# Graph attention on one core: the eight-head sum as three adds, masks for five tiles, later segment sums and a later store

**Profiler page.** One profiled execution on the slowest core, in us unless ns is written; L12 is line 12 of the kernel. 1 busy time (PEld: TensorE's weight loads), 2 busy tenths in 40 slices (PEclk: granted clock), 3 DMA queues, 4 the chain that ended last, 5 costly groups with the idle time before them and its releaser, 6 DMA issues. The chain is left out here.

```text
span 3465.4 us, 48155 instructions
## 1 busy us (share of the span) xinstructions
PE 2314.8 (67%) x12174; PEld 1725.8 (50%) x12174; DVE 2321.4 (67%) x5135; ACT 1400.1 (40%) x3837; POOL 2037.9 (59%) x1589
## 2 busy tenths in 40 slices
PE   0557655646888864877774588886544543899885
PEld 0456555533545443877764354544422222676763
DVE  3555665567999975221224799997667675888882
ACT  0223222213555530443432355553055563665662
POOL 2777777703666632756550266664188882488887
PEclk9766666657999988676765799998966665888896
DMA  2566766612444458999993243334878786778761
GB/s 59 145 179 182 197 186 177 187 55 70 113 113 113 113 126 207 256 287 272 282 272 123 68 114 111 109 109 113 212 179 199 190 202 156 192 183 191 177 153 34
DMA packets 197822, 555.00 MB, mean 160 GB/s; under 512 B 109455, under 2 KB 116848, under 8 KB 178546
## 3 DMA queue, kind: packets, MB, share of 16 engines
q1 hardware_dynamic: 105998, 490.25, 52.1%
q0 software_dynamic: 89600, 62.77, 9.2%
q10 hardware_dynamic: 2148, 1.08, 0.1%
HBM read 347.28 MB, written 211.20 MB: 161 GB/s over the span
## 5 line engine op out<-in xcount | busy, mean ns | idle before, releaser
L784 POOL DMA_INDIRECT out_rows<-aggr_out_row,aggr_index x400 | 534.4, 1336 | 375.2 <-issue 248.6
L806 DVE TENSOR_REDUCE aggr_part<-aggr_prod 125x96 f32<-125x768 f32 x400 | 584.4, 1461 | 0.1
L856 ACT ACTIVATE aggr_prod<-aggr_dst_v,aggr_alpha_c 125x96 f32<-125x96 f32 x1600 | 413.3, 341 | 398.9 <-PE aggr_dst_v L889 346.6
L454 POOL DMA_INDIRECT first_pairs<-in_x,first_index x400 | 484.3, 1211 | 134.9 <-issue 116.7
L886 PE MATMUL aggr_src_v<-all_w_heads,aggr_xT 96*125 96x384 f32 x800 | 340.1, 507 | 16.7 <-DMA aggr_xT<-pairT 16.7
L1181 POOL DMA_INDIRECT nodes_src_row<-out_rows,nodes_index x200 | 305.1, 1525 | 73.7 <-issue 55.9
L1371 POOL DMA_INDIRECT out<-edges_final,edges_index x200 | 299.1, 1496 | 77.6 <-issue 70.3
L1052 POOL DMA_INDIRECT second_row_edge<-out_rows,second_index x200 | 288.9, 1445 | 73.7 <-issue 55.9
L889 PE MATMUL aggr_dst_v<-all_w_heads,aggr_xT 96*125 96x384 f32 x800 | 327.2, 491 | 0.0
L875 PEld LDWEIGHTS aggr_sums<-aggr_part,aggr_same 125*125 125x125 f32 x800 | 118.1, 187 | 336.5 <-issue 210.5
L1192 PE MATMUL nodes_dense<-nodes_resT,all_w_bar 96*96 96x500 f32 x200 | 140.2, 873 | 201.4 <-DMA nodes_resT<-x1T 201.4
(11 more groups left out here) (227 smaller groups left out, 5413.1 us busy)
## 6 DMA issues: line engine op xcount, KB each, us to landing
aggr_xT<-pairT SPq DMA_DIRECT2D x40, 937.5 KB
norm_row<-out_rows SPq DMA_DIRECT2D x40, 840.0 KB
aggr_dst_row<-in_dst SPq DMA_DIRECT2D x40, 610.4 KB
h0T<-first_normT_node SPq DMA_DIRECT2D x20, 937.5 KB, 8.8
pairT<-first_normT_edge SPq DMA_DIRECT2D x20, 937.5 KB, 13.4
second_resT_node<-h0T SPq DMA_DIRECT2D x20, 937.5 KB
second_resT_edge<-pairT SPq DMA_DIRECT2D x20, 937.5 KB
x1T<-second_resT_node SPq DMA_DIRECT2D x20, 937.5 KB
```

Source lines behind the costliest of these rows:

```text
L454: pool.indirect_dma_start(pairs[b][:, j, :], None, A["x"], bass.IndirectOffsetOnAxis(index[b][:, j:j + 1], 0)).then_inc(gathered[b], 16)
L784: pool.indirect_dma_start(K.out[l][:, :], bass.IndirectOffsetOnAxis(index[b][:, j:j + 1], 0), out_row[b][:, j, :], None, bounds_check=N - ...
L806: nc.vector.tensor_reduce(part[q][:, :], prod[q][:, :, :].rearrange("p k f -> p f k"), AX.X, ALU.add).then_inc(part_ready, 1)
L856: last = nc.scalar.activation(prod[q][:, H + h, :], dst_v[s][0:P, h * D:(h + 1) * D], ACT.Copy, scale=alpha[b][:, H + h, j:j + 1])
```

**Timings so far.**

- median of 3 runs: 3469.97 us (3468.8 to 3480.36)
- profiled execution, its own time: 3467.2 us
- its span: 3465.4 us
- busy in 1000 to 1100 us (first aggregation): TensorE matmul, VectorE, ScalarE, GpSimd: 87.4, 99.2, 54.5, 61.1 us
- granted TensorE clock, the span / that stretch: 0.787 / 1.00 of full speed
- DMA engines' busy share in that stretch: 0.43

**Reference program.**

```python
# x [50000, 96]; src, dst [25000], sorted by dst; the kernel is a network of two GAT layers and one GIN layer
def _gat_layer(x, src, dst, W, a_src, a_dst, b):      # D = 96, H = 4 heads, self loops included
    h = (x @ W).reshape(N, H, D)
    alpha_src = jnp.einsum('nhd,hd->nh', h, a_src)
    alpha_dst = jnp.einsum('nhd,hd->nh', h, a_dst)
    e = jax.nn.leaky_relu(alpha_src[src] + alpha_dst[dst], NEG_SLOPE)
    m = jax.ops.segment_max(e, dst, num_segments=N)
    p = jnp.exp(e - m[dst])
    denom = jax.ops.segment_sum(p, dst, num_segments=N)
    alpha = p / (denom[dst] + 1e-16)
    msg = h[src] * alpha[:, :, None]
    out = jax.ops.segment_sum(msg, dst, num_segments=N)
    return out.mean(axis=1) + b
...
for l in range(L):                                    # L = 2
    out = _gat_layer(x, src, dst, W[l], att_src[l], att_dst[l], bias[l])
    out = (out - out.mean(axis=0)) / jnp.sqrt(out.var(axis=0) + EPS_BN) * gamma[l] + beta[l]
    x = jax.nn.relu(out) + x
```

**Change tried.** The reduce over eight heads becomes three adds, in place in `prod` and the last into `part`: heads 0 to 3 plus 4 to 7, then two plus two, then one plus one. In one pass of the loop VectorE does the first add for the tile before, the second for two tiles before, the third for three before. The masks are made for five tiles by one pair of operations instead of two tiles. Run sums and their copies come four tiles behind the matmuls instead of two. The sync engine stores chunk c - 2 behind the loads of chunk c, where it stored chunk c - 1 before. ScalarE's write into `prod` waits for the first add of the buffer's former tile instead of its reduce.

```diff
@@ -722,6 +722,7 @@
     V = H * D
+    LAG, MASKS = 4, ET // 2
     with Stage(nc, f"aggr{l}") as st:
         sb, pair, bank, sem, sems = st.sb, st.pair, st.bank, st.sem, st.sems
         xT = pair("xT", [D, COLS])
@@ -742,6 +743,7 @@
             sem(n) for n in ("masks_ready", "alpha_ready", "src_done", "dst_done", "src_prod", "dst_prod",
                              "part_ready", "sums_done", "out_evac"))
         pool_go, index_ready, blank, sp_go = (sem(n) for n in ("pool_go", "index_ready", "blank", "sp_go"))
+        halved, quartered = sem("halved"), sem("quartered")
         block = st.enter_context(nc.Block())
 
         @block.sync
@@ -755,14 +757,15 @@
                 wait(sp, dst_done, (c - 1) * ET)
                 sp.sem_inc(sp_go, 1)
                 sp.dma_start(xT[b][:, :], K.pairT[l][c]).then_inc(loaded[b], 16)
-                wait(sp, masks_ready, (c - 1) * (ET // 2))
+                wait(sp, masks_ready, (c - 1) * (ET // MASKS))
                 sp.sem_inc(sp_go, 1)
                 sp.dma_start(dst_row[b][:, :, :].rearrange("p j e -> p (j e)"),
                              bc(K.dst_rows[c].unsqueeze(0), [P, EDGES_C])).then_inc(row_loaded[b], 16)
-                if not first(c):
-                    store(c - 1, 1 - b)
+                if not first(c, 1):
+                    store(c - 2, b)
 
             over_chunks(sp, body)
+            store(CHUNKS - 2, 0)
             store(CHUNKS - 1, 1)
             for b in range(2):
                 sp.wait_ge(stored[b], 32 * CHUNKS // 2)
@@ -798,21 +801,33 @@
         def _(dve):
             nc.vector.memset(out_row[1][:, ET - 1, :], 0.0).then_inc(blank, 1)
 
-            def add_heads(c, b, j):
+            def halve(c, b, j):
                 q = place(b, j)
                 wait(dve, src_prod, c * ET + (j + 1))
                 wait(dve, dst_prod, c * ET + (j + 1))
+                nc.vector.tensor_tensor(prod[q][:, 0:H, :], prod[q][:, 0:H, :], prod[q][:, H:2 * H, :],
+                                        ALU.add).then_inc(halved, 1)
+
+            def quarter(c, b, j):
+                q = place(b, j)
+                wait(dve, halved, c * ET + (j + 1))
+                nc.vector.tensor_tensor(prod[q][:, 0:2, :], prod[q][:, 0:2, :], prod[q][:, 2:H, :],
+                                        ALU.add).then_inc(quartered, 1)
+
+            def last_pair(c, b, j):
+                q = place(b, j)
+                wait(dve, quartered, c * ET + (j + 1))
                 wait(dve, sums_done, c * ET + (j - 3))
-                nc.vector.tensor_reduce(part[q][:, :], prod[q][:, :, :].rearrange("p k f -> p f k"),
-                                        AX.X, ALU.add).then_inc(part_ready, 1)
+                nc.vector.tensor_tensor(part[q][:, :], prod[q][:, 0, :], prod[q][:, 1, :],
+                                        ALU.add).then_inc(part_ready, 1)
 
             def masks(c, b, j):
 
-                rows, at = dst_row[b][:, j:j + 2, :], bass.ds(c * ET + j, 2)
-                nc.vector.tensor_tensor(same[b][:, j:j + 2, :], rows,
-                                        bc(K.dst_f[:, at].unsqueeze(2), [P, 2, P]), ALU.is_equal)
-                nc.vector.tensor_tensor(carry[b][:, j:j + 2, :], rows,
-                                        bc(K.prev_last[:, at].unsqueeze(2), [P, 2, P]), ALU.is_equal).then_inc(masks_ready, 1)
+                rows, at = dst_row[b][:, j:j + MASKS, :], bass.ds(c * ET + j, MASKS)
+                nc.vector.tensor_tensor(same[b][:, j:j + MASKS, :], rows,
+                                        bc(K.dst_f[:, at].unsqueeze(2), [P, MASKS, P]), ALU.is_equal)
+                nc.vector.tensor_tensor(carry[b][:, j:j + MASKS, :], rows,
+                                        bc(K.prev_last[:, at].unsqueeze(2), [P, MASKS, P]), ALU.is_equal).then_inc(masks_ready, 1)
 
             def body(c, b, i):
                 wait(dve, src_prod, (c - 1) * ET)
@@ -825,17 +840,25 @@
                     wait(dve, part_ready, c * ET + (j - 3))
                     nc.vector.tensor_tensor(prod[q][:, 0:H, :], src_v[s][0:P, 0:V].rearrange("p (h f) -> p h f", h=H),
                                             bc(alpha[b][:, 0:H, j].unsqueeze(2), [P, H, D]), ALU.mult).then_inc(src_prod, 1)
-                    if j or not first(c):
-                        add_heads(*earlier(c, b, j, 1))
+                    if j >= 1 or not first(c):
+                        halve(*earlier(c, b, j, 1))
+                    if j >= 2 or not first(c):
+                        quarter(*earlier(c, b, j, 2))
+                    if j >= 3 or not first(c):
+                        last_pair(*earlier(c, b, j, 3))
                     if j == 0:
                         wait(dve, row_loaded[b], i * 16 + 16)
                         wait(dve, sums_done, (c - 1) * ET)
-                    if j % 2 == 0:
+                    if j % MASKS == 0:
                         masks(c, b, j)
 
             dve.wait_ge(blank, 1)
             over_chunks(dve, body)
-            add_heads(CHUNKS - 1, 1, ET - 1)
+            halve(CHUNKS - 1, 1, ET - 1)
+            for j in (ET - 2, ET - 1):
+                quarter(CHUNKS - 1, 1, j)
+            for j in (ET - 3, ET - 2, ET - 1):
+                last_pair(CHUNKS - 1, 1, j)
 
         @block.scalar
         def _(act):
@@ -851,25 +874,25 @@
                 for j in range(ET):
                     s, q = j % 2, place(b, j)
                     wait(act, dst_done, c * ET + (j + 1))
-                    wait(act, part_ready, c * ET + (j - 3))
+                    wait(act, halved, c * ET + (j - 3))
                     for h in range(H):
                         last = nc.scalar.activation(prod[q][:, H + h, :], dst_v[s][0:P, h * D:(h + 1) * D], ACT.Copy,
                                                     scale=alpha[b][:, H + h, j:j + 1])
                     last.then_inc(dst_prod, 1)
-                    if j >= 2 or not first(c):
-                        out(*earlier(c, b, j, 2), i)
+                    if j >= LAG or not first(c):
+                        out(*earlier(c, b, j, LAG), i)
 
             act.wait_ge(blank, 1)
             over_chunks(act, body)
-            for j in (ET - 2, ET - 1):
+            for j in range(ET - LAG, ET):
                 out(CHUNKS - 1, 1, j, None)
 
         @block.tensor
         def _(pe):
             def run_sums(c, b, j):
                 s, q = j % 2, place(b, j)
-                if j % 2 == 0:
-                    wait(pe, masks_ready, c * (ET // 2) + (j // 2 + 1))
+                if j % MASKS == 0:
+                    wait(pe, masks_ready, c * (ET // MASKS) + (j // MASKS + 1))
                 wait(pe, part_ready, c * ET + (j + 1))
                 wait(pe, out_evac, c * ET + (j - 1))
                 nc.tensor.matmul(sums[s][0:P, 0:D], lhsT=same[b][:, j, :], rhs=part[q][:, :], start=True, stop=False)
@@ -888,12 +911,12 @@
                     wait(pe, dst_prod, c * ET + (j - 1))
                     nc.tensor.matmul(dst_v[s][0:P, 0:V], lhsT=xT[b][:, (ET + j) * P:(ET + j + 1) * P], rhs=K.w[l][:, :],
                                      start=True, stop=True).then_inc(dst_done, 1)
-                    if j >= 2 or not first(c):
-                        run_sums(*earlier(c, b, j, 2))
+                    if j >= LAG or not first(c):
+                        run_sums(*earlier(c, b, j, LAG))
 
             pe.wait_ge(blank, 1)
             over_chunks(pe, body)
-            for j in (ET - 2, ET - 1):
+            for j in range(ET - LAG, ET):
                 run_sums(CHUNKS - 1, 1, j)
```

**Predicted.** VectorE bounds the aggregation before the change, TensorE after it at 1.91 us a tile: (2.21 - 1.91) x 400 = 120 us gained, about 8 given back for fill and drain; forecast 3360 us, range 3332 to 3405.

**Outcome.** The edit saved 4.0% of the run time.

The changed kernel takes 3333.76 us (median of 4 runs, 3319.61 to 3344.93) against 3471.59 us for the kernel before beside it: a ratio of 0.9597, 95% interval 0.9555 to 0.9638, so about 140 us less. The profiled execution took 3330.5 us, with a span of 3328.8.

What follows compares the result with a forecast made beforehand.

Steps and rivals of the forecast that it cites:

- What bounds the kernel: In the two aggregation stages before the change: VectorE has no idle time to speak of, at 2.21 us a tile.
- The price of the adds: VectorE's three adds replacing the reduce: 0.15 us plus 1.03 ns an element, so 0.54, 0.35 and 0.25, or 1.14 us.
- TensorE as the new limit: In the changed aggregation TensorE's stream without a wait takes 0.51, 0.68 and 0.68 us: 1.87 us a tile.
- seams: Chunk boundaries in TensorE's aggregation stream: with them 1.91 us a tile instead of 1.87.
- VectorE's own term: Multiply, adds and masks in the changed aggregation: 2.0 us less about 0.3 overlap plus some 0.05 waiting, about 1.75 us a tile.
- waiting on the last add: VectorE's wait on the third add of the eight-head sum in the aggregation: some 0.05 us a tile.
- The sum: Gain over both aggregations: (2.21 - 1.91) x 400 = 120 us, of which about 8 is given back.
- filling and draining: Fill and drain of the aggregation pipeline, two tiles longer after the change, give back about 8 us.
- The danger: GpSimd scatters in the aggregation wait out all of a tile's adds: 2.45 us a tile, some 3565 us; slower 0.05.
- The store order: Sync engine's order of stores and loads in the aggregation: claimed to be off the path; no time given.

**Why the direction was right and the gain too small.**

**The main cause.** VectorE's time for the sum over eight heads set the pace of both aggregations, and the change cut it: one reduce of 1.46 us a tile became three adds of 0.55, 0.35 and 0.25 us. A chunk of ten tiles fell from 22.2 to 18.45 us, and the kernel to 0.9597 of its time (0.9555 to 0.9638), about 140 us. With the reduce alone put back into the changed kernel the chunk went to 21.88 us and the kernel to 3461.84 to 3471.82 us in three executions, 0.9967 of before (0.9917 to 1.0018).

**What bounds the kernel: right.** The prediction said that VectorE had no idle time in the aggregation; it was busy 247.7 of 250 us.

**The price of the adds: right.** It priced an operation at 0.15 us plus 1.03 ns an element, from two operations of the trace, and got 0.54, 0.35 and 0.25 us; measured were 0.548, 0.350 and 0.250, and 0.80 for a mask of 625 elements against an estimate of 0.79. The Trainium skill, page "VectorE: DVE Perf Modes", section on the TRN2 errata, gives (N + 151)/0.96 ns for an fp32 `tensor_tensor` add of N elements; estimated by that the three take 0.557, 0.357 and 0.257 us, and the trace agrees within 3%. At the prediction's price a pass over 768 elements would take about 0.94 us (an estimate), so the reduce, at 1.46, was dear beyond its element count.

**The step that failed: TensorE as the new limit, at 1.87 us a tile and 1.91 with seams.** The prediction added up the distances between TensorE's instructions in the trace before. One of them, 0.51 us from the sums to the source matmuls, was taken in a tile where the weight load of the sums had just waited 0.47 us for the part sum of VectorE, as the timeline of the kernel before shows:

```profile
1112.19 0.29 PEld L875 LDWEIGHTS aggr_sums<-aggr_part,aggr_same 125*125 125x125 f32 x2 [0.47 <-DVE aggr_part L806]
```

The last distance was set equal to the one before. Where nothing waits, the distances are 0.41, 0.68 and 0.64: 1.73 us. With the masks emptied, so that VectorE had 219 us of work in 250, a tile took 1.727 us and the kernel 3284.04 us; a TensorE that needed 1.87 could not have done that. That the chunk fell from 18.45 to 17.27 us when only VectorE's work was cut also shows that VectorE, and not TensorE, set the pace of the changed kernel.

**VectorE's own term was too low.** The forecast was 1.75 us a tile, with 0.05 in it for waiting on the last add. Of the 18.45 us of a chunk about 0.26 is VectorE's waiting for TensorE; 18.19 is its own, 1.82 us a tile. What was too small is that wait on the last add. A multiply writes into a `prod` buffer and waits for the part sum of the tile that was there; this part sum is the last add directly before it in VectorE's program. A mask operation starts 0.17 us after the start of such an add, a multiply mostly 0.35:

```profile
969.12 0.25 DVE L821 TENSOR_TENSOR aggr_part<-aggr_prod 125x96 f32<-125x96 f32 x1
969.47 0.56 DVE L841 TENSOR_TENSOR aggr_prod<-aggr_src_v,aggr_alpha_c 125x384 f32<-125x384 f32 x1
...
973.98 0.25 DVE L821 TENSOR_TENSOR aggr_part<-aggr_prod 125x96 f32<-125x96 f32 x1
974.15 0.80 DVE L827 TENSOR_TENSOR aggr_same<-aggr_dst_row,all_dst_f 125x625 f32<-125x625 int32 x1
```

The source matmuls of the multiply shown began at 968.44 us and took 0.83, so it was not they that held it. Seven such places a chunk, at 0.18 us, are some 0.12 us a tile (an estimate; no run took this wait out). With masks for two tiles instead of five, mask operations stand in more of these places, no wait of VectorE is put down to the source matmuls and a chunk takes 18.17 us; the totals of the two forms, 0.9532 and 0.9597 of before, have overlapping intervals.

**The sum.** Forecast was (2.21 - 1.91) x 400 less 8 for filling and draining, 112 us. Measured by the distance of chunks it is (2.22 - 1.845) x 400 = 150; the two stages shrank by 143, so filling and draining took 7, about as forecast. The difference of 31 us is nearly all the 0.065 us a tile (26 us) by which the new pace was put too slow. The 3333.76 us measured lie at the foot of the range of 3332 to 3405 us, and 0.9597 of the 3469.97 us from which the forecast was reckoned is 3330, just below it. That the forecast came so near is partly luck, since two errors pulled against each other: with TensorE at 1.73 us, 0.04 for seams and VectorE left at 1.75, the same sum gives about 3302 us, farther off.

**The danger that did not come.** The prediction feared that every scatter on GpSimd waits out the adds of two SBUF tensors, with 3565 us at worst. In the changed kernel 86 of 137 scatters in 250 us take at most 1.20 us, and the mean is 1262 ns against 1336 before. GpSimd is busy 176.5 of 250 us and waits 34.1 us for ScalarE's copies, so it is not the limit. A scatter waited out only the operation that was under way when it began: the 51 of these 137 that took more than 1.25 us all ended 1.05 to 1.08 us after that operation, as the 3.76 us scatter of the last stage ended 1.07 us after its long add. Beside a mask operation of 0.80 us one grew to 1.83 us, beside the second add, of 0.35, one to 1.30. One of 1.19 us that began just before a multiply had two adds run under it and did not grow. The Trainium skill, page "SBUF — State Buffer", section "Who interferes with whom", says that a VectorE instruction with two SBUF inputs contends with a GpSimd instruction that reads SBUF, while `tensor_reduce` on trn2 never does. The trace agrees as far as it goes: a scatter took 3.76 us beside an add of 2500 elements in the last stage, and 1.21 us on average where it began beside a reduce. That price of a long operation was real; a row of short ones did not add up to it.

**The store order was off the path only because the change moved it.** The prediction called the store order off the path without asking what the old order would do behind sums that end four tiles later. With the store of chunk c - 1 put back ahead of the next loads, the kernel took 3548.99 to 3724.01 us. In the profiled execution the loads went out some ten microseconds late and VectorE waited 0.69 to 1.82 us for destination rows in each of eight chunks running. The three of these chunks that kept the full clock took 19.16 to 19.78 us instead of 18.45, about 43 us over 40 chunks (an estimate), so behind the later sums the old store order is on the path. Most of the loss goes with the clock: after a wait in which TensorE was idle for 2.04 us it went from 2.4 to 1.2 GHz and stayed there, and a chunk took 34 us. That the waits brought the clock down is not shown: one execution of the kernel with only the reduce put back, the later store kept, took 3665.25 us at a granted clock of 0.72.

**What to carry to other kernels.**

Read an engine's floor from instructions that wait for nothing, and look at the weight loads as well as the matmuls: a distance taken beside a wait holds part of that wait. When one engine does several steps of a pipeline in turn, look for an instruction that needs the result of the one directly before it: here each cost 0.18 us, and another operation between the two hid it. And when work is moved later, follow every transfer that waits for it and every load behind that transfer in the same queue.

**What the runs showed of the hardware.**

- One reduce of eight strided heads, 768 elements into 96, took 1.46 us, while adds over 672 elements in three operations took 1.15 us.
- With the old store order put back the granted TensorE clock was 0.50 from about 1020 to 1300 us with TensorE busy throughout; in the profile of the changed kernel it was 1.00 from 850 to 1150 us. Waits of 0.69 to 1.82 us for a load, once a chunk, had gone before; that they caused it is not shown.
- A multiply that waited for the result of the VectorE operation directly before it mostly started 0.35 us after that operation's start; an operation without such a wait started after 0.17 us.
- All 51 scatters of more than 1.25 us in 250 us of the changed kernel began beside a VectorE operation with two SBUF inputs and ended 1.05 to 1.08 us after it, whatever ran next.
- TensorE's busy time was 249.6 of 250 us in a run in which its weight loads waited 22.5 us for VectorE: matmul busy time hid the wait.
